# Softplus and Silu as ScalarE functions straight from PSUM, with a norm, a product and a y sum moved to other slots

## The edit

Silu of x and of z and softplus become one ScalarE function each (two parts for z and softplus), read from PSUM with bias and scale, written straight into xc, zs and dt. The tanh and identity passes, the softplus steps, the copy of xc, the sum and the two gate products on VectorE, the tiles cvt and zt and nine semaphores go; the lists of waits follow. Ahead of the first chunk a one-element call of Silu and of Softplus stands in front of the first use. In the slots: the z gate goes from 5 to 4, in_z on TensorE from 4 to 3 behind the output projection, ut (step_inputs) from 22 to 11, the first norm (ScalarE and GpSimd) from 22 to 23; in slot 0 the last y sum is issued ahead of the turn, and expert_scale moves into the first body. The declarations of tiles' semaphores are cut from the diff.

```diff
 
 LATE = 7
 
-PE_AT = dict(turn1=0, in_x=1, out_proj=(2, 3), in_z=4, delta=(6, 7, 8), turn2=7, gate=8, turn_gate=9,
+PE_AT = dict(turn1=0, in_x=1, out_proj=(2, 3), in_z=3, delta=(6, 7, 8), turn2=7, gate=8, turn_gate=9,
              turn_cw=11, add_h1=11, embed=(19, 20))
 Y_AT = dict(skip=21, sums=22, last_pair=23)
-ACT_AT = dict(copy1=0, x_evac=2, conv_tanh=3, scale_x=(9, 10), xc_high=4, z_evac=5, norm_apply2=5, copy2=7, gate_tanh=8, scores=9,
-              delta_evac=8, bc_high=8, bc_mid=10, cw_rows=11, lift_x=(11, 12), shift_x=(13, 14), xc_copy=21, residual=3, finish=23, relu=18, abs=19,
-              exp=20, ln=20, norm_apply1=22)
-DVE_AT = dict(mixer_out=1, conv=3, conv_gate=4, stats2=4, xc_low=5, z_gate=6, route_groups=9,
-              route_experts=9, bc_rest=9, route_weights=10, bc_parts=10, steps=22, embed_out=21, stats1=21,
-              step_inputs=22)
-POOL_AT = dict(inv_std2=4, norm_low2=5, with_out_b=9, inv_std1=21, norm_low1=22)
+ACT_AT = dict(copy1=0, x_evac=2, conv_gate=4, scale_x=(9, 10), xc_high=4, z_gate=4, norm_apply2=5, copy2=7, gate_tanh=8, scores=9,
+              delta_evac=8, bc_high=8, bc_mid=10, cw_rows=11, lift_x=(11, 12), shift_x=(13, 14), residual=3, finish=23,
+              norm_apply1=23)
+DVE_AT = dict(mixer_out=1, conv=3, stats2=4, xc_low=5, route_groups=9,
+              route_experts=9, bc_rest=9, route_weights=10, bc_parts=10, embed_out=21, stats1=21,
+              step_inputs=11)
+POOL_AT = dict(inv_std2=4, norm_low2=5, with_out_b=9, inv_std1=21, norm_low1=23)
 
 
 COLS = ["in_b_x", "in_b_z", "conv_w0", "conv_w1", "conv_w2", "conv_b", "delta_b", "D_param"]
...
         x_parts = [sb(f"x_parts{i}", [P, 3, CH], F16) for i in range(2)]
 
         xin = sb("xin", [P, PK])
-        cvt = sb("cvt", [P, PK])
-        zt = sb("zt", [P, PK])
-        sp_relu, sp_ln = zt, cvt
         xc = [sb(f"xc{i}", [P, PK]) for i in range(2)]
         xc_hi, xc_lo = (sb(name, [P, PK], F16) for name in ("xc_hi", "xc_lo"))
         xc_rest = sb("xc_rest", [P, CH], F16)
...
                     if post:
                         pe.wait_ge(s_eg_ready, (c - 3) * EX + E)
                     else:
-                        wait(pe, s_pd_read, c)
+                        wait(pe, s_dt_ready, c)
                 for tt in (2 * half, 2 * half + 1):
                     for k in range(KT):
                         last = mm(tok_tile(0, tt), xq[:, k * CH + tt * P:k * CH + (tt + 1) * P],
...
 
             def turn1(c):
 
-                turn(c, 0, [(s_ut_ready, c)])
+                turn(c, 0, [])
 
             def in_x(c):
                 pe.wait_ge(s_xt[0], c + 1)
...
                 elif k == 1:
                     pe.wait_ge(s_eg_ready, c * EX + 1)
                 elif pre:
-                    pe.wait_ge(s_pd_read, c + 3)
+                    pe.wait_ge(s_dt_ready, c + 3)
                 elif last_body:
-                    pe.wait_ge(s_ut_ready, c + 2)
+                    pe.wait_ge(s_dt_ready, c + 2)
+                    pe.wait_ge(s_eg_ready, c * EX)
                 if k == 0:
                     pe.wait_ge(s_w13_ready, 2)
                     pe.wait_ge(s_w2_ready, 1)
...
                 last.then_inc(s_e2_done, 1)
 
             def misc(slot, i, par, post, pre):
+                if post and slot == 0:
+                    y_last(i - 1)
                 if pre and slot == PE_AT["turn1"]:
                     turn1(i + 1)
-                if post and slot == 0:
-                    y_last(i - 1)
                 if pre and slot == PE_AT["in_x"]:
                     in_x(i + 1)
-                if pre and slot == PE_AT["in_z"]:
-                    in_z(i + 1)
                 if post and slot == PE_AT["turn2"]:
                     turn2(i - 1, pre)
                 if post and slot == PE_AT["gate"]:
...
                 for half in range(2):
                     if post and slot == PE_AT["out_proj"][half]:
                         out_proj(i - 1, half)
+                if pre and slot == PE_AT["in_z"]:
+                    in_z(i + 1)
                 for step in range(3):
                     if pre and slot == PE_AT["delta"][step]:
                         delta_bc(i + 1, step, post)
...
                     f(cv[:, dst], cv[:, dst], ACT.Identity, bias=conv_bias[:, part:part + 1],
                       scale=tap1[:, part:part + 1]).then_inc(s_cv0_ready, 1)
 
-            def z_evac(c):
+            def z_gate(c, par):
                 act.wait_ge(s_pz_done, c + 1)
-                wait(act, s_zs_ready, c)
-                wait(act, s_dt_ready, c)
+                wait(act, s_yg_ready, 2 * (c - 1))
                 for part, dst in enumerate((A, B)):
-                    last = f(zt[:, dst], zh[:, dst], ACT.Tanh, bias=col(col_half, "in_b_z", part),
-                             scale=in_half[:, 0:1])
-                last.then_inc(s_zt_ready, 1)
-
-                act.wait_ge(s_zt_ready, c + 1)
-                for part, dst in enumerate((A, B)):
-                    last = f(zh[:, dst], zh[:, dst], ACT.Identity, bias=col(col_half, "in_b_z", part),
-                             scale=in_half[:, 0:1])
-                last.then_inc(s_zh_ready, 1)
-
-            def conv_tanh(c):
+                    last = f(zs[par][:, dst], zh[:, dst], ACT.Silu, bias=col(cols, "in_b_z", part),
+                             scale=in_unscale[:, 0:1])
+                last.then_inc(s_zs_ready, 1)
+
+            def conv_gate(c, par):
                 act.wait_ge(s_cv2_ready, (c + 1) * 2)
-                wait(act, s_dt_ready, c)
-                f(cvt[:], cv, ACT.Tanh).then_inc(s_cvt_ready, 1)
+                wait(act, s_y_done, c - 1)
+                wait(act, s_ut_ready, c - 1)
+                f(xc[par][:], cv, ACT.Silu, scale=2.0).then_inc(s_xc_ready, 1)
 
             def xc_high(c, par):
                 act.wait_ge(s_xc_ready, c + 1)
                 wait(act, s_pd_done, c)
                 f(xc_hi[:], xc[par][:], ACT.Copy, scale=in_scale[:, 1:2]).then_inc(s_xc_hi, 1)
 
-            def delta_evac(c):
+            def delta_evac(c, par):
                 act.wait_ge(s_pd_done, c + 1)
-                wait(act, s_dt_ready, c)
+                wait(act, s_ut_ready, c - 1)
                 for part, (dst, src) in enumerate(((A, F[0]), (B, F[1][:, 0:HALF]))):
-                    last = f(sp_ln[:, dst], src, ACT.Identity, bias=col(cols, "delta_b", part),
+                    last = f(dt[par][:, dst], src, ACT.Softplus, bias=col(cols, "delta_b", part),
                              scale=xc_unscale[:, 0:1])
-                last.then_inc(s_pd_read, 1)
-
-            def softplus(c, step):
-
-                if step == "relu":
-                    act.wait_ge(s_pd_read, c + 1)
-                    act.wait_ge(s_zs_ready, c + 1)
-                    f(sp_relu[:], sp_ln[:], ACT.Relu).then_inc(s_relu_ready, 1)
-                if step == "abs":
-                    act.wait_ge(s_relu_ready, c + 1)
-                    f(sp_ln[:], sp_ln[:], ACT.Abs).then_inc(s_abs_ready, 1)
-                if step == "exp":
-                    act.wait_ge(s_abs_ready, c + 1)
-                    f(sp_ln[:], sp_ln[:], ACT.Exp, scale=-1.0).then_inc(s_spe_ready, 1)
-                if step == "ln":
-                    act.wait_ge(s_spe_ready, c + 1)
-                    f(sp_ln[:], sp_ln[:], ACT.Ln, bias=1.0).then_inc(s_spl_ready, 1)
-
-            def xc_copy(c, par, home):
-
-                act.wait_ge(s_xc_ready, c + 1)
-                if home is cv and c + 1 < n_chunks:
-                    act.wait_ge(s_h0_ready, c + 2)
-                elif home is cv:
-                    act.wait_ge(s_eg_ready, (c - 1) * EX)
-                else:
-                    act.wait_ge(s_zs_ready, c + 1)
-                f(home, xc[par][:], ACT.Copy).then_inc(s_xc_copied, 1)
+                last.then_inc(s_dt_ready, 1)
 
             def bc_high(c, par):
                 act.wait_ge(s_pbc_done, c + 1)
...
                     copy_turned(i + 1, 0)
                 if pre and slot == ACT_AT["x_evac"]:
                     x_evac(i + 1)
-                if pre and slot == ACT_AT["xc_copy"]:
-                    xc_copy(i + 1, 1 - par, cv)
                 if post and slot == ACT_AT["residual"]:
                     residual(i - 1)
                 if post and slot == ACT_AT["finish"]:
                     finish(i - 1)
-                if pre and slot == ACT_AT["conv_tanh"]:
-                    conv_tanh(i + 1)
+                if pre and slot == ACT_AT["conv_gate"]:
+                    conv_gate(i + 1, 1 - par)
                 if pre and slot == ACT_AT["xc_high"]:
                     xc_high(i + 1, 1 - par)
-                if pre and slot == ACT_AT["z_evac"]:
-                    z_evac(i + 1)
+                if pre and slot == ACT_AT["z_gate"]:
+                    z_gate(i + 1, 1 - par)
                 if post and slot == ACT_AT["norm_apply2"]:
                     norm_apply(i - 1, 1, h1)
```

(64 more changed lines are left out.)

## The computation

```python
def _forward(x, ...):                       # x: (B, 64 tokens, 192) per image, after a layernorm
    A = -jnp.exp(A_log)                     # (192, 16)
    xz = jnp.einsum('bld,ed->ble', x, in_w) + in_b
    x_in, z = jnp.split(xz, 2, axis=-1)
    x_c = conv_general_dilated(x_in, conv_w, padding=((1, 1),), feature_group_count=192)
    x_conv = jax.nn.silu(x_c + conv_b)
    delta = jax.nn.softplus(jnp.einsum('bld,ed->ble', x_conv, delta_w) + delta_b)
    B_sel, C_sel = x_conv @ B_proj_w.T, x_conv @ C_proj_w.T
    def step(h, t_in):
        dt, b_t, c_t, x_t = t_in
        A_bar = jnp.exp(dt[:, :, None] * A[None, :, :])
        h = A_bar * h + dt[:, :, None] * b_t[:, None, :] * x_t[:, :, None]
        return (h, jnp.sum(h * c_t[:, None, :], axis=-1))
    _, y = jax.lax.scan(step, h0, ...)
    y = (y + x_conv * D_param) * jax.nn.silu(z)
    return jnp.einsum('bld,ed->ble', y, out_w) + out_b

h = tokens(x)                               # (64, 3, 128, 128), 8-bit fake quant, 16x16 patches, 192 channels
h = h + _forward(_layernorm(h), ...)
h = h + ffn(_layernorm(h))                  # gate, best 2 of 8 experts by group, silu(x w1) * (x w3), w2, one shared expert
```

## Where the time went without the edit

| | before |
|---|---|
| time, median of 3 | 763.68 us |
| the profiled execution's own time | 762.57 us |
| its span | 760.7 us |
| busy: PE / DVE / ACT / POOL | 587.6 / 610.5 / 473.1 / 582.7 us |
| from 538 to 620 us (the last full body): PE / DVE / ACT / POOL | 68.8 / 71.2 / 51.5 / 72.9 us of 82.0 |
| in it POOL waited for: DVE scans / ACT xh / PE y sum | 3.8 / 1.6 / 1.4 us |
| ACT_TABLE_LOAD | 17, of 1283 ns each |
| granted TensorE clock, mean | 0.878 |

### Profiler output for the unedited kernel

How to read it: one execution, slowest core, us unless ns; L and a number is a source line. 1 busy time by engine, 2 the same in 40 slices (tenths; PEclk the granted TensorE clock), 3 DMA queues, 4 the chain that set the end, 5 groups by cost and what they waited for, 6 DMA issues and landing times.

```text
span 760.7 us, 9795 instructions
## 1 busy us (share of the span) xinstructions
PE 587.6 (77%) x3058; PEld 340.2 (45%) x3058; DVE 610.5 (80%) x976; ACT 473.1 (62%) x725; POOL 582.7 (77%) x494
## 2 busy tenths in 40 slices
PE   2433555769987898779977998689878985998497
PEld 1212213426653464436644565257434653465255
DVE  6878577989888997989898988898898978895152
ACT  3377789787567856776777756886675464341321
POOL 0107899699978998889879996989889978997122
PEclk9665556999999999889997999899999997899699
DMA  8322324234532462336233643233324432431021
GB/s 320 155 83 92 124 93 166 84 92 149 172 128 67 142 221 89 90 130 206 84 105 93 206 144 115 88 124 117 105 90 142 138 105 83 139 122 40 0 84 48
DMA packets 43043, 90.80 MB, mean 119 GB/s; under 512 B 5584, under 2 KB 28496, under 8 KB 41840
## 3 DMA queue, kind: packets, MB, share of 16 engines
q1 hardware_dynamic: 42992, 90.18, 35.5%
HBM read 85.57 MB, written 3.54 MB: 117 GB/s over the span
## 4 chain that ended last, share of the span: by engine, by line
POOL 37%; PE 21%; issue 20%; DVE 10%; ACT 8%; DMA 2%; SPq 1%; POOLq 0%; DVEq 0%; ACTq 0%
POOL hc L1649 19%; POOL work L1668 7%; POOL ya L1657 5%; PE pf L550 5%; PE pf L794 3%; POOL xl L1628 3%; PE pg L550 3%; DVE hs L1304 2%; PE pg L679 2%; PE pf L726 2%; PE pf L711 2%; PE pf L724 2%; DVE stats L1219 1%; ACT xs L900 1%; DVE xc L1246 1%
## 5 line engine op out<-in xcount | busy, mean ns | idle before, releaser
L1304 DVE TENSOR_TENSOR_SCAN hs<-decay,pb 128x512 f32<-128x512 f32 x192 | 234.4, 1221 | 42.3 <-ACT decay L1025 12.9
L1649 POOL TENSOR_TENSOR hc<-hs,cg 128x512 f32<-128x512 f32 x168 | 217.7, 1297 | 29.7 <-DVE hs L1304 29.6
L1657 POOL TENSOR_TENSOR ya<-ya,hc 128x512 f32<-128x512 f32 x144 | 184.1, 1279 | 11.3
L794 PE MATMUL pf<-w,work 128*128 128x192 f32 x576 | 108.1, 331 | 11.4 <-POOL work L1668 11.2
L794 PEld LDWEIGHTS pf<-w,work 128*128 128x128 f32 x576 | 96.5, 191 | 24.9 <-POOL work L1668 16.6
L1668 POOL TENSOR_TENSOR work<-work,cwg 128x512 f32<-128x512 f32 x64 | 81.5, 1274 | 29.9 <-DMA cwg<-cw_home 18.4
L666 PE MATMUL pb<-bc,sel 96*128 96x512 bf16 x128 | 54.4, 427 | 60.0 <-DVE hs L1304 57.6
L1296 DVE TENSOR_TENSOR pb<-pb,ut 128x512 f32<-128x512 f32 x128 | 87.7, 685 | 8.3 <-PE pb L666 8.1
L1025 ACT ACTIVATE decay<-dt,a_neg 128x504 f32<-128x504 f32 x128 | 89.9, 705 | 4.3 <-DVE hs L1304 3.4
L550 PE MATMUL pf<-x_parts,w_hi 128*128 128x512 f16 x240 | 68.7, 397 | 3.9 <-ACT cvt L973 3.9
L1649 POOL TENSOR_TENSOR ya<-hs,cg 128x512 f32<-128x512 f32 x24 | 30.3, 1274 | 50.1 <-DVE hs L1304 37.0
(11 more groups left out here) (216 smaller groups left out, 1159.3 us busy)
## 6 DMA issues: line engine op xcount, KB each, us to landing
cg<-c_home SPq DMA_DIRECT2D x64, 512.0 KB, 3.6
cg<-c_home SPq DMA_DIRECT2D x128, 128.0 KB, 3.8
cwg<-cw_home SPq DMA_DIRECT2D x32, 512.0 KB, 4.1
xs<-in_x_dram SPq DMA_DIRECT2D x7, 1536.0 KB, 7.7
out_dram<-h SPq DMA_DIRECT2D x8, 384.0 KB, 2.6
work<-in_w_dram SPq DMA_DIRECT2D x2, 1152.0 KB, 11.9
xs<-in_x_dram SPq DMA_DIRECT2D x2, 768.0 KB, 6.4
w<-in_w_dram SPq DMA_DIRECT2D x1, 864.0 KB, 14.7
```

The lines of the kernel that those rows point to most:

```text
L794: last = mm(tok_tile(2, tt), eh[k % EH_RING][:, tt * P:(tt + 1) * P], w2[:, e, :], start=False, stop=(k == EX - 1), skip_group_check=True)
L1304: v.tensor_tensor_scan(hs[u % H_RING], decay[u % A_RING], b[:], 0.0, ALU.mult, ALU.add).then_inc(s_h_ready, 1)
L1649: g.tensor_tensor(dst, hs[u % H_RING], cg[slot][:, j, :], ALU.mult).then_inc(s_hc_ready, 1)
L1657: g.tensor_tensor(ya[:, j, :], ya[:, j, :], hc[j], ALU.add).then_inc(s_y_added, 1)
```

## On the chip

Change in run time: +2.6%.

The changed kernel takes 783.24 us (median; 782.50 to 783.88) against 763.79 us for the kernel before: ratio 1.0255, interval 1.0238 to 1.0273. It is 19.5 us slower, and just above the range of the prediction (754 to 781 us).

A forecast was written before the change was run, and what follows sets the result against it. It took a round trip of short steps between two chunks as the bound. Six full chunks at +1.5 to +3 us gave +9 to +18, the start -4 to -5, net +4 to +14: 770 us, range 754 to 781.

The forecast's parts named there:

- Three tables, four loads instead of two: Per chunk on ScalarE: Silu, Softplus and Exp need three tables, so four loads of 1.28 us instead of two.
- The loads in slots 4 and 5 delay the routing by 0.7 to 1.3 us: Ahead of the second norm: two loads add 2.56 us, the dropped z pass returns 1.2; routing 0.7 to 1.3 us later.
- The loads in slots 8 and 9 leave VectorE waiting about 1.9 us: At the bc pass, which ends 0.7 us before VectorE wants it: 2.56 us of loads leave VectorE waiting about 1.9.
- The ut product in slot 11 puts 0.95 us in front of the first expert products: VectorE, slot 11: the moved ut product stands ahead of the first expert products and adds 0.95 us.
- The y sum ahead of the turn and the norm's move by a slot give 0.2 us: Last y sum ahead of the turn, norm in slot 23: waits go on engines the round trip passes by; 0.2 us gained.
- +3 us per full body if all lands, 1.5 if half does; ahead of the first chunk -4 to -5: Sum over six full chunks: +9 to +18 us; the softplus chain gone ahead of the first chunk: -4 to -5 us.
- The rival: Whole round trip: freed VectorE and GpSimd time moves it forward, loads fall into waits, about 750 us; faster given 0.29.

## Review

### Why the direction was right and the size too small

**The main cause.** Silu, Softplus and Exp need three different activation tables, so each body of the changed kernel makes four table loads of 1.28 us where the kernel before had two, and the four stand where ScalarE holds up the next step of the round trip that binds the kernel between two chunks (norm, turn, projections, second norm, gate, routing). With Tanh and Exp in the place of Silu and Softplus (the same passes with other values, and no load in the loop), everything else of the change kept, the kernel took 756.3 us instead of 783.2; the kernel before with four such loads and two one-element passes added to each body took 795.2 us instead of 762.9. So the four loads cost 27 to 32 us. What is left of the change without them, the loss of the two old loads around Ln included, earns 7.4 us (763.76 to 756.34), 3.4 of it before the first full body. The Trainium skill, page "ScalarE activation tables: per-element evaluation and per-set limits", section "What a function is on this engine", says that two functions in different sets are one table load of 1283 ns apart; by that rule, the trace agrees: every load took 1283 ns, and Silu and Softplus passes took as long as Tanh and Exp passes.

**"Three tables, four loads instead of two."** Right: 32 loads in the span against 17.

**"The loads in slots 4 and 5 delay the routing by 0.7 to 1.3 us."** This is the term that was mis-sized: the routing came 2.2 us later. The second norm came 1.35 us later and GpSimd's step of it 1.15, at the upper end of what was reckoned. The other 1.1 us arose on TensorE, whose matmuls between the copy of the turn and the gate's tanh ran at a granted clock of 0.55 to 0.70 where before they ran at 1.00. With the Silu loads alone taken out the stretch was at 0.93 to 1.00 and the routing at 30.4 us behind the first norm's shift, from 34.15; with the Softplus loads alone taken out it stayed at 0.55 to 0.75 and the routing at 34.1. The prediction priced the delay as time on ScalarE alone and had no term for TensorE's clock behind it. That the low clock in this stretch goes and comes with the Silu loads is measured. How it comes about is not: TensorE was busy less in the 8 us ahead (4.78 us instead of 6.47), and the clock was low there in both kernels, but no run changed TensorE's idle time alone.

**"The loads in slots 8 and 9 leave VectorE waiting about 1.9 us."** Right: 1.61 us at the bc product and 0.35 us at the scan before it; with Exp for Softplus both waits vanish and the period shrinks by 2.0 us. It was reckoned from the slack of 0.7 us that the timeline before showed, and it held.

**"The ut product in slot 11 puts 0.95 us in front of the first expert products."** The size was near, 0.6 us per body, but the step it was charged to is wrong. GpSimd works without a gap up to the first expert weighing, and its product with C that starts beside the ut product took 1.90 us instead of 1.27; that is the 0.6 us. With the ut product put back to slot 22 this step took 1.26 us again, and yet the kernel took 782.2 us, practically the same. There the product lay beside GpSimd's steps of the first norm at the head of the round trip, and stretched the last one from 0.20 to as much as 0.75 us. The prediction saw only the steps that stand behind the product on VectorE, and not the engine that runs beside it; the changed product reads both its sources from SBUF, the one before read one of them from PSUM and left GpSimd's steps as long as they were.

**"The y sum ahead of the turn and the norm's move by a slot give 0.2 us."** Right in substance: the mixer's output product came 1.46 us earlier and the residual, at 15.06 us behind the norm's shift, not at all; with both moves undone the kernel took 782.6 us. The waits that went away (1.33 us of VectorE, 1.36 of GpSimd) were of engines that the round trip passes by.

**"+3 us per full body if all lands, 1.5 if half does; ahead of the first chunk -4 to -5."** The sum failed too. The terms as listed (0.7 to 1.3, 1.9, 0.95, less 0.2) add up to 3.35 to 3.95 us per body, not 3; in six bodies and with the start that is +15 to +20, or 779 to 784 us. The forecast of 770 us rested on the rounded sum and on halving it, though the prediction had found a path without slack, on which each term lands in full. Measured were +4.2 per body: 2.2 up to the routing (0.7 to 1.3 expected), 1.9 in the wait behind it (1.9), 0.65 beside the ut product (0.95), and 0.55 less behind the first weighing. The start gave 3.4 us.

That the unhalved list comes out near the measured time is in part luck: more than half of the missing 1.1 us of the clock is made up by a ut term that was too large and by the 0.55 us, of which the list had 0.2 and for another reason.

**The rival: "the freed VectorE and GpSimd time moves the round trip forward, 750 us."** It did not: VectorE lost 18.7 us of work, and the round trip kept its length up to the residual (15.10 us behind the norm's shift before, 15.06 after).

### What to carry to other kernels

Before a chain of cheap passes is replaced by one function of ScalarE, count table loads per loop body, not instructions, and look where each load falls: the pair costs 2.56 us wherever ScalarE has no idle time ahead of the next consumer. By the same reckoning functions of another table should pay where all calls of a body stand together or in ScalarE's idle time; no run here tried that. The old softplus chain, five passes and two loads, stood in slots 18 to 22 where GpSimd was behind anyway, and the whole change with no loads left at all earned 0.9 us of a period of 81.4. When a path is found on which nobody waits, the terms on it are added in full, with the TensorE clock of the stretch behind each new wait as a term of its own. And before a product is moved, or its source goes from PSUM to SBUF, look at what GpSimd does beside it.

### What the runs showed of the hardware that was not expected

In all eight kernels GpSimd's short norm steps on 128x4 elements (the one that makes rstd aside) take 0.20 us, and up to 1.01 us where they start while VectorE runs a sum, product or subtraction of 128x768 with two SBUF sources: they end about 0.06 us behind VectorE's instruction, so the length depends on how early in it they start. GpSimd's product with C, otherwise 1.27 us long, took 1.90 to 1.96 there in the full bodies. The kernel before had it too, at the sum that made dt (VectorE and GpSimd, timeline):

```profile
537.66 1.08 DVE L1280 TENSOR_TENSOR dt<-zt,cvt 128x768 f32<-128x768 f32 x1
537.89 0.92 POOL L1616 TENSOR_TENSOR vare<-mv,ln_eps 128x4 f32<-128x4 f32 x1
538.77 0.20 POOL L1617 TENSOR_TENSOR neg_mean<-mv,minus_one 128x4 f32<-128x4 f32 x1
```

With that sum gone from slot 22, three of the four bodies looked at gained 0.72 us between the first weighing and the next norm's shift (33.86 to 33.14 us); this is the one gain inside the loop that is still there with the loads in place. The Trainium skill, page "SBUF — State Buffer", section "Who interferes with whom", says that a VectorE instruction with two SBUF inputs contends with a GpSimd instruction that reads SBUF; by that rule, the trace agrees in these places.

The costs of the two pairs of loads do not add up. Taking the Silu loads out of the changed kernel gave 21.9 us, the Softplus loads 10.3, both together 26.9. In the kernel with neither pair the routing began later (30.93 us) than in the one with the Softplus loads left (30.37), at a clock of 0.87 to 1.00 against 0.93 to 1.00 in the stretch of the gate. Why TensorE fared a little worse there was not tried.
